# Low products of the base pass moved to the change pass, in a GRU and ternary FFN kernel

## What was changed

- The rounded, transposed states of the base pass go to 16 slots in SBUF (`turned_base`) in place of a ring of three. The low products of the base pass are no longer made in that pass; in the change pass each step adds them to the next step's bank, right behind the gates. The change pass's own low products stay as they were.
- Products with x are single matmuls: 12 a step in steps 3 to 13 (8 in step 7), behind the gates, in place of two jobs of 8 a step in steps 3 to 10.
- Weight pieces have 1024 columns in place of 512; the steps in which abs and mean are taken are moved; the rounding of a piece is one step later than its tanh.
- The scaled identity `by_c` is made on GpSimd; the scales of the weights are computed before the input of step 3; the low weights are split one piece a step in place of two.

```diff
-    PIECE = 512
+    PIECE = 1024
...
+        turned_base = late[:, 0:STEPS * P // 2].bitcast(F16).rearrange("p (s n) -> p s n", s=STEPS)
...
+        def turned(t):
+            return turned_base[:, place(t), :] if kind(t) == "base" else change_hi[:, t % RING, :]
...
-        X_JOBS = [(BLIND + i // 2, i % 2) for i in range(2 * (STEPS - AHEAD))]
+        X_SHARES = {t: 8 if place(t) == STEPS - 1 else 12 for t in range(BLIND, STEPS - 2)}
...
-        READY = (5, 19, 35)
-        MEAN = (11, 27, 43)
-        AT_ONCE = 2
+        READY = (5, 18, 35)
+        MEAN = (9, 26, 43)
...
-            return pieces(READY, t, (AT_ONCE + 1, AT_ONCE, AT_ONCE))
+            return pieces(READY, t, (2, 1, 1))
...
-            return pieces([t0 + 1 for t0 in MEAN], t, (AT_ONCE,) * 3)
+            return pieces([t0 + 1 for t0 in MEAN], t, (1, 1, 1))
...
+                if t == BLIND - 1:
+                    pool.wait_ge(scales_done, 1)
+                    pool.tensor_tensor(by_c[:, :], identf[:, :], C.broadcast_to([P, P]), ALU.mult).then_inc(by_done, 1)
...
-            pe.wait_ge(scales_done, 3)
+            pe.wait_ge(by_done, 1)
...
-                    products(t, change_hi[:, t % RING, :], whh_hi, False).then_inc(sums_ps, 1)
-                    products(t, change_hi[:, t % RING, :], whh_hi, True).then_inc(update_ps, 1)
+                    products(t, turned(t), whh_hi, False).then_inc(sums_ps, 1)
+                    products(t, turned(t), whh_hi, True).then_inc(update_ps, 1)
...
-                if stored(kind(t - 1)):
-                    if t - 1 == BASE:
-                        pe.wait_ge(split_done, SPLITS)
+                if kind(t - 1) == "change":
                     products(t - 1, change_hi[:, (t - 1) % RING, :], whh_lo, False)
                     products(t - 1, change_hi[:, (t - 1) % RING, :], whh_lo, True).then_inc(rest_ps, 1)
-                if (job := x_part(t, 0)) is not None:
-                    x_matmuls(*job)
...
                     put_gates(t + 1, main_count)
+                if t + 1 < MAIN and kind(t + 1) == "change":
+                    if t + 1 == BASE + STEPS:
+                        pe.wait_ge(split_done, SPLITS)
+                    products(t + 1, turned_base[:, place(t + 1), :], whh_lo, False)
+                    products(t + 1, turned_base[:, place(t + 1), :], whh_lo, True)
...
+                for m in x_share(t):
+                    x_matmuls(AHEAD + m // X_MATMULS, [m % X_MATMULS])
...
-                if (job := x_part(t, 1)) is not None:
-                    x_matmuls(*job)
...
-                for i, m in tanh_pieces(t):
+                for i, m in tanh_pieces(t - 1):
...
                 if t == BLIND - 1:
                     dve.wait_ge(max_ps, 3)
                     one_of_row()
-                    take_x(BLIND + 1)
-                    take_x(BLIND + 2)
+                share_of_new(t, main_count.stored(min(t - 1, LAST - 1)) if t + 1 < MAIN else 0)
+                if t == BLIND - 1:
+                    weight_scales()
                 if BLIND <= t + 1 < MAIN:
                     next_input(t + 1)
-                if t == BLIND - 1:
-                    weight_scales()
...
-                    for i in range(BLIND + 3, AHEAD):
+                    for i in range(BLIND + 1, AHEAD):
                         take_x(i)
                 for i in x_ready(t):
                     take_x(i)
...
-                if 3 <= t < 3 + SPLITS // 2:
+                if 3 <= t < 3 + SPLITS:
```

More of the change, by code:

```diff
@@ L208, in gru_ffn_program @@
          hist_done, shift_ps, start_done) = STEP_SEMS
-        rest_ps, table_set, diag_done = (sem(n) for n in ("rest_ps", "table_set", "diag_done"))
+        rest_ps, table_set, diag_done, by_done = (sem(n) for n in ("rest_ps", "table_set", "diag_done", "by_done"))
         settled_sb, all_settled, count_sb, pass_ended, pe_go, act_go, pool_go, hist_ready = (
@@ L239, in differs, with rests @@
             return mode in ("change", "last")
+        def turned(t):
+            return turned_base[:, place(t), :] if kind(t) == "base" else change_hi[:, t % RING, :]
+        def rests(t):
+            return t - (BASE + STEPS) + 1
         def stored(mode):
@@ L261, in x_before, with x_share @@
             return i if i > TOGETHER + 2 else (1 if i > TOGETHER + 1 else 0)
[L263 to L268, removed]
+        def x_share(t):
+            done = sum(n for s, n in X_SHARES.items() if s < t)
+            return range(done, min(done + X_SHARES.get(t, 0), X_MATMULS * (STEPS - AHEAD)))
         def x_ready(t):
-            return [AHEAD + n // 2 for n in range(1, len(X_JOBS), 2) if X_JOBS[n][0] == t]
-        READY = (5, 19, 35)
-        MEAN = (11, 27, 43)
-        AT_ONCE = 2
+            return [AHEAD + m // X_MATMULS for m in x_share(t) if m % X_MATMULS == X_MATMULS - 1]
+        READY = (5, 18, 35)
+        MEAN = (9, 26, 43)
         LOG = MEAN[-1] + 1
@@ L517, in x_matmul, with x_matmuls @@
                                  stop=(k == KC - 1), skip_group_check=True)
-            def x_matmuls(i, part):
-                if part != 1:
+            def x_matmuls(i, these):
+                if these[0] == 0:
                     at_least(pe, x_sb, x_before(i))
-                half = X_MATMULS // 2
-                these = {None: range(X_MATMULS), 0: range(half), 1: range(half, X_MATMULS)}[part]
                 for m in these:
                     last = x_matmul(i, m // KC, m % KC)
-                if part != 0:
+                if these[-1] == X_MATMULS - 1:
                     last.then_inc(x_ps, 1)
@@ L672, in _ @@
                         .then_inc(bias_ps, 1)
-            x_matmuls(TOGETHER, None)
-            x_matmuls(TOGETHER + 1, 0)
+            x_matmuls(TOGETHER, range(X_MATMULS))
+            x_matmuls(TOGETHER + 1, range(X_MATMULS))
             to_row(rowm[:, KC:KC + 1], max_done, 2)
-            x_matmuls(TOGETHER + 1, 1)
+            x_matmuls(TOGETHER + 2, range(KC))
             everywhere(P + 1, 2)
-            for i in range(TOGETHER + 2, AHEAD):
-                x_matmuls(i, None)
-            pe.wait_ge(scales_done, 3)
+            x_matmuls(TOGETHER + 2, range(KC, X_MATMULS))
+            pe.wait_ge(by_done, 1)
             pe.wait_ge(hn_sb, 1)
@@ L884, in _ @@
                             .then_inc(whh_hi_done, 1)
-                    act.wait_ge(scales_done, 3)
+                    act.wait_ge(scales_done, 2)
                 step(t, kind(t), main_count)
                 if BASE < t and stored(kind(t - 1)):
-                    act.wait_ge(rest_ps, main_count.stored(t - 1))
+                    if kind(t - 1) == "change":
+                        act.wait_ge(rest_ps, rests(t - 1))
                     keep_update(t - 1, place(t - 1))
@@ L896, in _ @@
                     act.wait_ge(raw_in[m * LOADS // PIECES], 16 * i + 16)
-                    at_least(act, abs_chain, PIECES * i + m - 1)
-                    act.activation(scr[:, m % 2, :], raw[:, piece(m)], ACT.Abs, accum_out=asum[:, i, m:m + 1])\
+                    at_least(act, abs_chain, PIECES * i + m)
+                    act.activation(scr[:, :, :], raw[:, piece(m)].rearrange("p (i n) -> p i n", i=2), ACT.Abs,
+                                   accum_out=asum[:, i, m:m + 1])\
                         .then_inc(abs_chain, 1)
@@ L997, in next_input @@
                 dve.wait_ge(flat_done, main_count.inputs(t))
-                dve.transpose(change_hi[:, t % RING, :], change_flat[:, t % 2, :]).then_inc(change_done, 1)
+                dve.transpose(turned(t), change_flat[:, t % 2, :]).then_inc(change_done, 1)
             def keep_gates(t):
-                dve.wait_ge(rest_ps, main_count.stored(t))
+                if kind(t) == "change":
+                    dve.wait_ge(rest_ps, rests(t))
                 dve.tensor_scalar(gates[:, place(t), 0:2 * P], sum_bank[slot(t)][:, 0:2 * P], INV_C, None, ALU.mult)\
@@ L1044, in weights_work @@
             def weights_work(t):
-                for i, m in tanh_pieces(t):
+                for i, m in tanh_pieces(t - 1):
                     dve.wait_ge(wtanh_done, PIECES * i + m + 1)
                     if i == 0 and m == 0:
+                        dve.wait_ge(split_done, SPLITS // KC * (KC - 1))
+                    if i == 1 and m == 0:
                         dve.wait_ge(split_done, SPLITS)
-                    if i == 1 and m == 0:
                         dve.wait_ge(x_ps, STEPS)
@@ L1244, in weight_scales @@
                 dve.tensor_tensor(C, W_SCALE, H_SCALE, ALU.mult).then_inc(scales_done, 1)
+                dve.wait_ge(scales_done, 1)
+                dve.tensor_scalar(INV_C.bitcast(I32), C.bitcast(I32), -1.0, float(254 << 23), ALU.mult, ALU.add)\
+                    .then_inc(scales_done, 1)
                 for k, j in ((1, slice(KC // 2, KC)), (2, slice(0, KC)), (3, slice(0, KC))):
@@ L1247, in weight_scales @@
                         .then_inc(whh_hi_done, 1)
[L1248 to L1251, removed]
```

(11 more changed lines are left out.)

## The computation

```python
def cell(h, x):
    gi = x @ W_ih + b_ih
    gh = h @ W_hh + b_hh
    r = sigmoid(i_r + h_r)
    z = sigmoid(i_z + h_z)
    n = tanh(i_n + r * h_n)
    return (1.0 - z) * n + z * h

def _ternary_quant(w):
    s = mean(abs(w))
    return round(tanh(w / (s + EPS))) * arctanh(s)

def _linear_bit(x, w, g):
    return act_quant(rmsnorm(x, g)) @ ternary_quant(w).T

h = silu(_linear_bit(hs, w1, g1)) * _linear_bit(hs, w2, g2)
out = x + _linear_bit(h, w3, g3)
```

## The kernel as it stood

| what | value |
|---|---|
| median of 3 runs | 277.35 us (275.55 to 277.95) |
| the profiled execution's own time | 276.1 us |
| its span on the slowest core | 274.3 us |
| spans of the 8 cores | 270.4 to 274.3 us |
| PE (matmul) busy | 198.6 us, 72% of the span |
| DVE busy | 170.4 us, 62% |
| ACT busy | 183.0 us, 67% |
| POOL busy | 106.9 us, 39% |
| chain that ended last | PE 28%, ACT 26%, DVE 25%, issue 7%, DMA 7% |

### One profiled run, no edit

The page is one execution under the profiler, slowest core; times in us unless marked ns, Lnnn a source line. Parts: engine busy times, 40 slices in busy tenths (PEclk is TensorE's granted clock), DMA queues, the critical chain, the costliest instruction groups (busy, mean ns, idle before and its releaser), DMA issues.

```text
span 274.3 us, 10479 instructions; the slowest of 8 cores (270.4 to 274.3 us)
## 1 busy us (share of the span) xinstructions
PE 198.6 (72%) x4396; PEld 119.8 (44%) x4396; DVE 170.4 (62%) x507; ACT 183.0 (67%) x484; POOL 106.9 (39%) x235
## 2 busy tenths in 40 slices
PE   0799889998976665466766665657778858798691
PEld 0243344544554554354554554444335533643340
DVE  0032687868467775455677776565677685578981
ACT  2006846677668878688688899886787755675940
POOL 0030202224333332245555555444677664236500
PEclk9998899999999999999999999999999995999997
DMA  6999992000000443400004446000000000000011
GB/s 164 270 334 355 334 331 90 2 2 2 6 2 2 158 166 145 155 5 2 2 5 158 156 155 215 22 2 2 5 2 2 1 2 2 0 1 2 0 38 47
DMA packets 6499, 22.96 MB, mean 84 GB/s; under 512 B 672, under 2 KB 1064, under 8 KB 5296
## 3 DMA queue, kind: packets, MB, share of 16 engines
q1 hardware_dynamic: 5840, 22.02, 24.0%
q10 hardware_dynamic: 608, 0.22, 0.4%
HBM read 21.72 MB, written 0.52 MB: 81 GB/s over the span
## 4 chain that ended last, share of the span: by engine, by line
PE 28%; ACT 26%; DVE 25%; issue 7%; DMA 7%; SPq 2%; POOL 2%; DVEq 1%; POOLq 0%; ACTq 0%
PE bank L551 12%; DMA stage<-w_hh 7%; ACT keep_new L777 6%; PE bank L516 5%; DVE share_new L980 5%; ACT opened L771 5%; ACT inner L779 5%; DVE change_hi L998 5%; DVE change_flat L994 4%; ACT opened L774 4%; PE bank L543 3%; PE bank L632 3%; PE bank L614 3%; DVE whh_lo L1041 2%; ACT whh_hi L866 1%
## 5 line engine op out<-in xcount | busy, mean ns | idle before, releaser
L551 PE MATMUL bank<-whh_hi,change_hi 128*32 128x128 f16 (+1 forms) x1696 | 45.8, 249 | 47.6 <-DVE change_hi L998 46.2
L551 PEld LDWEIGHTS bank<-whh_hi,change_hi 128*32 128x32 f16 x1696 | 36.2, 97 | 63.1 <-DVE change_hi L998 57.6
L516 PE MATMUL bank<-stage 128*32 128x384 f32 x512 | 48.8, 516 | 8.4 <-DMA stage<-w_ih 8.4
L349 POOL TENSOR_TENSOR share_old<-opened,hcur 128x128 f32<-128x128 f32 x52 | 24.7, 476 | 71.3 <-ACT opened L774 71.0
L543 PE MATMUL bank<-gates,by_c 128*32 128x128 f32 (+1 forms) x848 | 46.1, 334 | 3.8 <-issue 2.5
L364 POOL TENSOR_TENSOR hcur<-share_new,share_old 128x128 f32<-128x128 f32 x56 | 30.8, 550 | 34.4 <-DVE share_new L980 34.4
L771 ACT ACTIVATE opened<-bank,sc 128x128 f32<-128x128 f32 x53 | 19.4, 367 | 36.2 <-PE bank L551 36.1
L980 DVE TENSOR_TENSOR share_new<-inner,keep_new 128x128 f32<-128x128 f32 x56 | 18.8, 337 | 27.2 <-ACT inner L779 27.2
L543 PEld LDWEIGHTS bank<-gates,by_c 128*32 128x32 f32 x848 | 23.8, 111 | 23.9 <-issue 12.7
L905 ACT ACTIVATE raw<-raw,at 128x512 f32<-128x512 f32 x48 | 31.7, 708 | 0.0
L968 DVE SCALAR_TENSOR_TENSOR bank<-bank,sc,opened 128x128 f32<-128x128 f32 x53 | 18.9, 356 | 20.2 <-ACT opened L771 19.0
(11 more groups left out here) (150 smaller groups left out, 284.2 us busy)
## 6 DMA issues: line engine op xcount, KB each, us to landing
raw<-w SPq DMA_DIRECT2D x12, 1024.0 KB, 6.4
stage<-w_ih SPq DMA_DIRECT2D x4, 768.0 KB, 12.2
stage<-w_hh SPq DMA_DIRECT2D x3, 768.0 KB, 18.6
stage<-x_t SPq DMA_DIRECT2D x4, 256.0 KB, 9.6
gains<-g SPq DMA_DIRECT2D x1, 1024.0 KB, 31.3
stage<-w_hh SPq DMA_DIRECT2D x2, 384.0 KB, 21.4
stage<-x_res SPq DMA_DIRECT2D x1, 512.0 KB, 6.5
out<-room_a SPq DMA_DIRECT2D x2, 256.0 KB, 2.1
```

Source lines behind the costliest of these rows:

```text
L516: return pe.matmul(x_home(i)[tile(j), P:], xT[:, k, tile(place(i))], wih[:, k, j, :], start=(k == 0), stop=(k == KC - 1), skip_group_check ...
L551: last = pe.matmul(to[slot(t)][tile(j), 0:cols.stop - cols.start], state[:, tile(k)], w[:, k, j, cols], start=False, stop=False, skip_grou ...
```

## Expected

The prediction took the kernel around the change to be a chain of dependent steps, a free one about 3.38 us. Its terms gave 277.35 - 1 - 1.5 - 1 = 273.85 us; it predicted 273.8 us, range 268.5 to 278.5.

## Timing with the edit

The kernel now needs 2.5% more time.

The changed kernel takes 284.74 us (median of 5 runs, 282.05 to 290.87) where the kernel before takes 276.96 us (median of 5, 275.53 to 277.95). The ratio is 1.0254 with a 95% interval of 1.0203 to 1.0305: slower by 2.5%. In some runs of these programs one die ran longer at a lower clock (290.87 us is one); medians count them, while ratios, and the single times given for the last two experiments, leave them out.

What follows compares the result with a forecast made beforehand.

Steps and rivals of the forecast that it cites:

- The failed step: Change pass: TensorE idles 1.31 us before each step's hidden products, so 32 more low products (about 0.66 us) cost nothing.
- strongest way to the other side: Change pass: denser TensorE instructions during a weight load bring two or three more stalls like the 2.51 us one; 280.5 us.
- That the low products come out of idle time in the base pass: Base pass: the low products there are taken from TensorE's idle time, except in steps 9 and 10.
- Twelve products with x a step: Steps 3 to 13: TensorE needs 3.3 us a step, promising 8 us; shared-bank waits lose some 7 us; gain about 1 us.
- 1.5 us at the start: Before step 3: scales no longer wait behind two takes of x, scaled identity made on GpSimd; gain about 1.5 us.
- 1 us from weight pieces of 1024 columns: Weight pieces: ScalarE saves some fixed cost and one weight's abs no longer meets the previous tanh; gain about 1 us.

Runs made afterwards that it cites:

- the last two experiments: Kernel before with four large extra products per change-pass step: 275.9, 280.08 us; changed kernel with low products back in base pass and w3 loads cut: 274.69, 276.77 us.

## Review

### Why the prediction was wrong

The prediction said 273.8 us with a range of 268.5 to 278.5; the kernel took 284.74 us. The main cause of the loss is that the change pass (steps 24 to 39) now feeds TensorE 112 small matmuls a step in place of 80 while the feed-forward weight w3 is being loaded (four times 1 MB), and TensorE's instruction blocks, fetched by DMA, come too late behind that load: the change pass grew from 55.3 us to a median of 60.85 us, and 64.2 us on the core that ends last, with single stalls of up to 3.33 us there and up to 4.98 us on another core. Each stall of over 0.7 us stands at the first matmul of a block of 128 and ends 1.2 to 1.6 us after the packet with that block has landed. With the load of w3 cut to 32 KB a quarter and nothing else altered the changed kernel took 275.29 us; with the moved products alone put back into the base pass (steps 8 to 23) it took 279.35 us; and with 32 small matmuls a step, whose results nothing reads, added to the change pass of the kernel before, that kernel took 283.92 us. In those runs the kernel before took 275.93 us.

- **The failed step: that another 32 low products a step fit into TensorE's idle time of the change pass "at no cost".** By TensorE's time they do fit: without a stall the step stays at 3.37 us, with 0.56 us to spare. The step counted working time alone. The price was in instructions per microsecond: a block of 256 lasts 3.86 us instead of 5.4 us, the next one is fetched only about when it begins, and a fetch that waits behind a weight load arrives too late. The forecast cost of nothing was 5.5 us in the change pass of the median core, and 8.9 us on the core that ends last. The prediction had denser TensorE instructions during a weight load as its strongest way to the other side, with two or three more stalls and 280.5 us, but the chance of being slower by over 1% was put at 0.13; it did not say that these stalls were fetches. The stall of 2.51 us in the profile before, at the end of a weight load (DMA busy from 110.2 to 115.0 us, TensorE back at 115.67 us), was evidence that the kernel was near that edge; it should have weighed more. And the end is set by the slowest of eight cores, so a stall that comes by chance counts at its worst: the cores' median span grew by 5.5 us (271.75 to 277.25), the slowest by 8.6 us.
- **That the low products come out of idle time in the base pass, so that taking them away gains nothing there.** No gain came, and the longer idle time had a price that the prediction left out. On seven cores the granted clock fell to half between 88 and 91 us, during or just behind a wait of TensorE of 2.7 us for VectorE in step 14. On three of them it stayed there for 23.9 us, and steps 14 to 24 took 38.7 us instead of 36.1; on a fourth for 13.7 us. Why it came back after 3.4 us on the other three, and did not fall on the eighth core, with the same instructions, no run shows. With four large products a step added in steps 14 to 22 these steps took 36.0 to 36.1 us on all cores; the kernel gained nothing (283.69 us), since the cores that end last lose their time in the change pass.
- **Twelve products with x a step: a promise of 8 us, nearly all lost to the shared bank, 1 us left.** The mechanism is right: TensorE waits until VectorE has taken the finished column group in exactly the steps named, 4, 5, 8, 11 and 12, for 0.94 to 1.94 us. The 1 us was not there: from the hidden products (those with the hidden state) of step 3 to those of step 14 a median core takes 46.4 us in both kernels. In the timeline of TensorE after:

```profile
47.56 1.50 PE L526 MATMUL bank<-stage 128*32 128x384 f32 x16 [1.94 <-DVE gates L967]
...
52.60 0.85 PE L526 MATMUL bank<-stage 128*32 128x384 f32 x8 [0.94 <-DVE gates L967]
...
64.33 0.85 PE L526 MATMUL bank<-stage 128*32 128x384 f32 x8 [0.95 <-DVE gates L967]
...
76.92 1.50 PE L526 MATMUL bank<-stage 128*32 128x384 f32 x16 [1.63 <-DVE gates L967]
...
81.99 0.85 PE L526 MATMUL bank<-stage 128*32 128x384 f32 x8 [0.97 <-DVE gates L967]
```

- **1.5 us at the start.** Somewhat too much: the hidden products of step 3 begin at a median of 38.1 us, against 39.3 us, so 1.2 us came. Step 14 gives that back, which the prediction did not see. Behind its transpose VectorE (core 7) has a take of x, the gates of step 13, a split of the low weights and a rounding of 1024 columns in a row (86.16 to 88.56 us) before it can turn to the candidate, and the step takes 4.82 us in place of 3.32 us.
- **1 us from weight pieces of 1024 columns.** Near in size: without stalls the change pass takes 54.6 us against 55.3 us, and the last pass 54.0 against a median of 54.6 us, 1.3 us together. That the pieces are the reason is not shown, as no run changes them alone; three cores of the kernel before had a last pass of 54.0 us already.

### What to carry to other kernels

Before work is moved into an engine's idle time, count its instructions as well as its microseconds: a stream of small matmuls that runs beside large loads can be limited, as here, by how soon its next 256 instructions arrive. A stretch marked "issue" in the chain of waits, in the middle of a group whose inputs are ready and beside a busy DMA, was the sign here that this edge was near. And where the time is that of the slowest of eight cores, such stalls are paid at the worst core, so look at every core's stages and not at one profile.

### What the runs showed of the hardware

- A stall of instruction fetch can be told by counting: all 100 stalls of over 0.7 us behind 35 us, in eight profiled kernels, stand at multiples of 128 matmuls with their 128 weight loads from each other. In the stall of 3.33 us the block's packet on the instruction queue began when the 1 MB load ended (after 155.8 us), took 0.95 us (5.4% of 16 engines in 1.1 us), and TensorE went on at 158.15 us, some 1.4 us later.
- TensorE was found to have about one block in hand and no more: the packet of a block began 0.6 to 0.8 us after the block before had begun where no large load stood in the way (three blocks with the loads of w3 cut), and beside the load it ran out 3.15 us after the stall before (151.68 to 154.83 us), having run just 128 matmuls. The Trainium skill ("Runtime: NRT & Kernel Launch", "Instruction fetch mechanics") gives TensorE an instruction memory of 2048 instructions. By that figure it could go on for some 30 us (an estimate: eight times 3.86 us) before it has to wait for a packet; the trace does not bear this out.
- After the stall of 3.33 us the granted clock was 0.50 from 159.0 to 162.4 us and the next products took 1.53 us in place of 0.84 us, so a stall can cost more than its own length.
- Busy time alone does not tell how much TensorE does: from 95 to 105 us it was busy 6.43 us at a clock of 1.00 on a core with four matmuls of 384 columns a step added, and 6.39 us at a clock of 0.50 on a core without them. The added matmuls cost the steps nothing (36.0 to 36.1 us for steps 14 to 24, as on the four cores of the changed kernel with the full clock for all or nearly all of them).
